# Table stage of a state-space, attention and expert kernel: high powers by doubling in PSUM, low roundings on ScalarE, table products re-dealt between VectorE and GpSimd

**Trace summary.** How to read it: one execution, slowest core, us unless ns; L and a number is a source line. 1 busy time by engine, 2 the same in 40 slices (tenths; PEclk the granted TensorE clock), 3 DMA queues, 4 the chain that set the end, 5 groups by cost and what they waited for, 6 DMA issues and landing times.

```text
span 1143.7 us, 22893 instructions
## 1 busy us (share of the span) xinstructions
PE 1000.6 (87%) x6818; PEld 603.9 (53%) x6912; DVE 933.1 (82%) x2359; ACT 730.1 (64%) x1191; POOL 422.5 (37%) x618
## 2 busy tenths in 40 slices
PE   0006999948999999999999999999999999999997
PEld 0005899824555555555555555555555555555553
DVE  8998999845888887888888888888888888888875
ACT  5403666645666666767777767676677667666753
POOL 1675666563333333333333333333333333333321
PEclk9999999979999999999999999999999999999999
DMA  1001222191010001110000001100000000000001
GB/s 33 0 0 38 64 65 66 43 119 28 29 38 37 37 37 46 48 44 37 37 37 37 37 37 42 41 37 37 37 37 37 37 37 37 37 37 37 37 22 44
DMA packets 34417, 45.19 MB, mean 40 GB/s; under 512 B 12640, under 2 KB 22240, under 8 KB 34400
## 3 DMA queue, kind: packets, MB, share of 16 engines
q1 hardware_dynamic: 24912, 41.84, 10.1%
q0 software_dynamic: 9488, 3.15, 2.5%
HBM read 15.09 MB, written 16.78 MB: 28 GB/s over the span
## 4 chain that ended last, share of the span: by engine, by line
PE 54%; ACT 8%; issue 8%; DVE 6%; POOL 4%; POOLq 0%; ACTq 0%; DVEq 0%
PE bank L64 12%; PE bank L758 10%; PE bank L704 5%; PE bank L779 5%; PE bank L705 5%; PE bank L706 5%; PE bank L670 4%; PE bank L671 4%; PE bank L672 4%; ACT yt L845 3%; ACT x_hi L868 2%; DVE stats L939 2%; ACT p_hi L850 2%; POOL scale L627 2%; PE bank L742 1%
## 5 line engine op out<-in xcount | busy, mean ns | idle before, releaser
L758 PE MATMUL bank<-up,yt 128*128 128x512 bf16 x961 | 232.9, 379 | 3.4
L625 POOL TENSOR_SCALAR scale<-moments 128x1 f32<-128x1 f32 x128 | 28.5, 223 | 524.9 <-DVE moments L942 522.0
L492 PE MATMUL mix<-p,q 128*128 128x128 f32 x512 | 103.8, 285 | 102.6 <-DVE q L449 102.6
L758 PEld LDWEIGHTS bank<-up,yt 128*128 128x128 f16 x1024 | 98.8, 98 | 100.0 <-DVE hidden L999 0.6
L999 DVE SCALAR_TENSOR_TENSOR hidden<-bank,gates,silu 128x128 bf16<-128x128 f32 x512 | 140.7, 343 | 1.6 <-ACT silu L855 1.5
L492 PEld LDWEIGHTS mix<-p,q 128*128 128x128 f32 x512 | 79.2, 195 | 108.0 <-issue 107.9
L850 ACT ACTIVATE p_hi<-bank 128x512 f16<-128x512 f32 x128 | 76.1, 595 | 83.3 <-PE bank L64 79.3
L779 PE MATMUL bank<-down,hidden_t 128*128 128x512 bf16 x481 | 114.6, 379 | 3.4 <-DVE hidden_t L1007 1.7
L855 ACT ACTIVATE silu<-bank 128x512 f32<-128x512 f32 x128 | 76.4, 597 | 55.8 <-PE bank L758 55.5
L959 DVE TENSOR_TENSOR p_lo<-bank,p_hi 128x512 f16<-128x512 f32 x128 | 88.2, 689 | 18.2 <-ACT p_hi L850 17.1
L704 PE MATMUL bank<-p_hi,xt_hi 128*128 128x512 f16 x256 | 98.3, 384 | 2.8 <-ACT x_hi L868 0.5
(11 more groups left out here) (152 smaller groups left out, 2213.2 us busy)
## 6 DMA issues: line engine op xcount, KB each, us to landing
out<-h_t SPq DMA_DIRECT2D x64, 256.0 KB, 2.0
h<-h_t SPq DMA_DIRECT2D x31, 512.0 KB, 2.9
c<-in_c SPq DMA_DIRECT2D x128, 64.0 KB, 2.2
up<-in_w POOLq DMA_DIRECT2D x16, 128.0 KB, 4.4
down<-in_w POOLq DMA_DIRECT2D x1, 1024.0 KB, 10.3
h_t<-in_log_dt SPq DMA_DIRECT2D x1, 128.0 KB, 3.2
h_t<-in_w_imag SPq DMA_DIRECT2D x2, 64.0 KB, 2.7
h_t<-in_log_w_real SPq DMA_DIRECT2D x2, 64.0 KB, 2.5
```

The lines of the kernel that those rows point to most:

```text
L492: last = nc.tensor.matmul(PS[2 * p + s][:, h * P:(h + 1) * P], W[term][s][:, h, :, :].rearrange("p a1 a0 -> p (a1 a0)"), W["p"][p][:, :, s ...
L758: last = mm(F[2 * half + w][:], W["yt"][:, c, 0, k, :], W["up"][:, k, half, w, :], start=(k == 0), stop=(k == LC - 1))
```

**Timings so far.**

| what | us |
|---|---|
| median of the kernel | 1143.88 |
| profiled execution, its own time | 1145.49 |
| profiled execution, span | 1143.7 |
| VectorE has the angle in turns and the magnitudes' exponent (L208 ends) | 13.84 |
| ScalarE: 27 Exp rows of 256 (L281), from 13.50 | 8.38 |
| ScalarE: Abs of 2,816 elements per partition (L289) / Sin of 2,816 (L295) | 2.54 / 2.63 |
| ScalarE: Abs of 4,096 (L289) / Sin of 4,096 (L295) | 3.62 / 3.69 |
| VectorE: rounding of one row (L214) / fraction of one row (L218), mean | 0.21 / 0.34 to 0.42 |
| VectorE: subtraction over 4,096 elements (L216) | 2.29 |
| VectorE: one-row product, chained, start to start (L243 to L247) | 0.46 |
| VectorE: reciprocal (L242) | 1.75 |
| VectorE starts the expm1 part (L224) / ends v (L254) | 32.75 / 64.07 |
| VectorE: low sines, 4,096 elements (L260), from 64.22 | 7.04 |
| ScalarE starts the first work of `mix_tokens` (L403) | 93.20 |
| TensorE's first matmul (L492) | 96.54 |

**Computes.**

```python
dt = jnp.exp(log_dt)                            # (256,)
w = -jnp.exp(log_w_real) + 1j * w_imag          # (256, 64)
dtA = w * dt[:, None]
K = dtA[:, :, None] * jnp.arange(L)             # L = 512
Cm = Cc * (jnp.exp(dtA) - 1.0) / w
K = jnp.einsum('chn,hnl->chl', Cm, jnp.exp(K))
return 2 * K.real
...
h = h + _L0_attn_ref(_layernorm(h, axis=-1))
h = h + _L0_ffn_ref(_layernorm(h, axis=-1), ...)
```

**Patch.** The eight high rows are no longer each made by angle and magnitude. Only three powers (16, 32 and 64) are; v stands in row 0 of two PSUM tiles, and three doublings (rows 0 to 0, 1, then 0 to 3, then 0 to 7) multiply the rows that are there by one such power. The last doubling writes its sums to the high tables in SBUF, and ScalarE copies the first four rows there. The roundings of the low rows move from VectorE to ScalarE (15 rows, as row 0 is set to 1 and 0 by memsets), and the low rows are handled in two parts (7 and 8 rows). VectorE works on the factor v before it makes the low fractions. GpSimd has only the low cosines and the coarse rows to multiply.

```diff
@@ -79,12 +79,13 @@
     N = D["w_imag"].shape[0]
     M = T["coarse_b"].shape[1] + 1
-    POWERS = [a0 for a0 in range(FINE_LO)] + [FINE_LO * a1 for a1 in range(FINE // FINE_LO)] \
+    DOUBLINGS = (FINE // FINE_LO).bit_length() - 1
+    POWERS = [a0 for a0 in range(FINE_LO)] + [FINE_LO << j for j in range(DOUBLINGS)] \
         + [FINE * m for m in range(1, M)]
     HI0 = FINE_LO
-    CO0 = HI0 + FINE // FINE_LO
+    CO0 = HI0 + DOUBLINGS
     ALL = len(POWERS)
-    LO_HALF = FINE_LO // 2
+    LO_HALVES = (slice(1, FINE_LO // 2), slice(FINE_LO // 2, FINE_LO))
     def by_power(table):
         return T[table][:].rearrange("p h a -> p a h")
@@ -99,12 +100,14 @@
     decay_ready = sem("decay_ready")
     lo_turns = sem("lo_turns")
     hi_turns = sem("hi_turns")
+    lo_whole = sem("lo_whole")
     sines_ready = sem("sines_ready")
-    waves_ready = sem("waves_ready")
+    hi_cos_ready = sem("hi_cos_ready")
+    hi_sin_ready = sem("hi_sin_ready")
+    lo_cos_ready = sem("lo_cos_ready")
+    lo_sin_ready = sem("lo_sin_ready")
     abs_ready = sem("abs_ready")
-    v_known = sem("v_known")
-    sin_v_ready = sem("sin_v_ready")
-    hi_scaled = sem("hi_scaled")
+    first_half = sem("first_half")
     with nc.Block() as block:
@@ -142,28 +145,17 @@
             G.tensor_copy(T["expert_ids"][:], T["ids_int"][:]).then_inc(consts_set, 1)
             G.memset(T["minus_half"][:], -0.5).then_inc(consts_set, 1)
             G.memset(T["quarter"][:], 0.5 * HALF_TURN).then_inc(consts_set, 1)
-
-
-            pool.wait_ge(waves_ready, 1)
-            hi = slice(HI0, CO0)
-            G.tensor_tensor(T["cosine"][:, hi, :], T["cosine"][:, hi, :], T["size"][:, hi, :], ALU.mult)
-            G.tensor_tensor(T["frac"][:, hi, :], T["frac"][:, hi, :], T["size"][:, hi, :], ALU.mult).then_inc(hi_scaled, 1)
+            G.memset(T["round"][:], ROUND).then_inc(consts_set, 1)
+            G.memset(by_power("lo_cos")[:, 0, :], 1.0)
+            G.memset(by_power("lo_sin")[:, 0, :], 0.0)
+
+
+            for n, some in enumerate(LO_HALVES):
+                pool.wait_ge(lo_cos_ready, n + 1)
+                G.tensor_tensor(by_power("lo_cos")[:, some, :], T["cosine"][:, some, :], T["size"][:, some, :], ALU.mult)
             co = slice(CO0, ALL)
             G.tensor_tensor(T["coarse_a"], T["cosine"][:, co, :], T["size"][:, co, :], ALU.mult)
             G.tensor_tensor(T["coarse_b"][:], T["frac"][:, co, :], T["size"][:, co, :], ALU.mult)
-
-            def low_cosines(some):
-                G.tensor_tensor(by_power("lo_cos")[:, some, :], T["cosine"][:, some, :], T["size"][:, some, :], ALU.mult)
-
-            pool.wait_ge(waves_ready, 2)
-            low_cosines(slice(0, LO_HALF))
-
-            pool.wait_ge(hi_scaled, 1)
-            pool.wait_ge(v_known, 1)
-            for to, v in (("sin_vi", "vi"), ("sin_vr", "vr")):
-                G.tensor_tensor(T[to], T["frac"][:, hi, :], T[v][:].unsqueeze(1).to_broadcast([P, CO0 - HI0, H]), ALU.mult)\
-                    .then_inc(sin_v_ready, 1)
-            low_cosines(slice(LO_HALF, FINE_LO))
         @block.vector
         def _(dve):
@@ -209,15 +201,17 @@
             V.sem_inc(angle_ready, 1)
-            for first, end, done in ((HI0, ALL, hi_turns), (0, HI0, lo_turns)):
-                for i in range(first, end):
-                    last = V.tensor_scalar(T["whole"][:, i, :], turns, float(POWERS[i]), ROUND, ALU.mult, ALU.add)
-                step(last)
-                step(V.tensor_scalar(T["whole"][:, first:end, :], T["whole"][:, first:end, :], ROUND, None, ALU.subtract))
-                for i in range(first, end):
+            def fractions(some, done):
+                step(V.tensor_scalar(T["whole"][:, some, :], T["whole"][:, some, :], ROUND, None, ALU.subtract))
+                for i in range(some.start, some.stop):
                     last = V.scalar_tensor_tensor(out=T["frac"][:, i, :], in0=turns, scalar=float(POWERS[i]),
                                                   in1=T["whole"][:, i, :], op0=ALU.mult, op1=ALU.subtract)
                 last.then_inc(done, 1)
+
+            for i in range(HI0, ALL):
+                last = V.tensor_scalar(T["whole"][:, i, :], turns, float(POWERS[i]), ROUND, ALU.mult, ALU.add)
+            step(last)
+            fractions(slice(HI0, ALL), hi_turns)
             y, e = T["y"][:], T["e"][:]
@@ -247,28 +241,45 @@
             step(V.tensor_tensor(t, er, wi, ALU.mult))
             step(V.tensor_tensor(gi, gi, t, ALU.add))
             lo, hi = slice(0, N), slice(N, P)
-            vr, vi = T["vr"], T["vi"]
-            step(V.scalar_tensor_tensor(out=vr[lo, :], in0=gr[lo, :], scalar=2.0, in1=d[lo, :], op0=ALU.mult, op1=ALU.mult))
-            step(V.scalar_tensor_tensor(out=vi[lo, :], in0=gi[lo, :], scalar=-2.0, in1=d[lo, :], op0=ALU.mult, op1=ALU.mult))
-            step(V.scalar_tensor_tensor(out=vr[hi, :], in0=gi[hi, :], scalar=2.0, in1=d[hi, :], op0=ALU.mult, op1=ALU.mult))
-            step(V.scalar_tensor_tensor(out=vi[hi, :], in0=gr[hi, :], scalar=2.0, in1=d[hi, :], op0=ALU.mult, op1=ALU.mult))
-
-            V.sem_inc(v_known, 1)
-
-
-            dve.wait_ge(waves_ready, 2)
-            step(V.tensor_tensor(by_power("lo_sin"), T["frac"][:, 0:HI0, :], T["size"][:, 0:HI0, :], ALU.mult))
-
-
-            dve.wait_ge(hi_scaled, 1)
-            co = T["cosine"][:, HI0:CO0, :]
-            for to, v in (("hi_a", vr), ("hi_b", vi)):
-                step(V.tensor_tensor(T[to], co, v[:].unsqueeze(1).to_broadcast([P, CO0 - HI0, H]), ALU.mult))
-            dve.wait_ge(sin_v_ready, 1)
-            V.tensor_tensor(T["hi_a"], T["hi_a"], T["sin_vi"], ALU.subtract)
-            dve.wait_ge(sin_v_ready, 2)
-            V.scalar_tensor_tensor(out=T["hi_b"], in0=T["hi_b"], scalar=-1.0, in1=T["sin_vr"],
-                                   op0=ALU.mult, op1=ALU.subtract)
+            xa, xb = T["x_re"], T["x_im"]
+            step(V.scalar_tensor_tensor(out=xa[lo, 0, :], in0=gr[lo, :], scalar=2.0, in1=d[lo, :], op0=ALU.mult, op1=ALU.mult))
+            step(V.scalar_tensor_tensor(out=xb[lo, 0, :], in0=gi[lo, :], scalar=2.0, in1=d[lo, :], op0=ALU.mult, op1=ALU.mult))
+            step(V.scalar_tensor_tensor(out=xa[hi, 0, :], in0=gi[hi, :], scalar=2.0, in1=d[hi, :], op0=ALU.mult, op1=ALU.mult))
+            step(V.scalar_tensor_tensor(out=xb[hi, 0, :], in0=gr[hi, :], scalar=-2.0, in1=d[hi, :], op0=ALU.mult, op1=ALU.mult))
+
+
+            for n, some in enumerate(LO_HALVES):
+                dve.wait_ge(lo_whole, n + 1)
+                fractions(some, lo_turns)
+
+
+            twos = slice(HI0, CO0)
+            dve.wait_ge(hi_cos_ready, 1)
+            step(V.tensor_tensor(T["turn_cos"], T["cosine"][:, twos, :], T["size"][:, twos, :], ALU.mult))
+            dve.wait_ge(hi_sin_ready, 1)
+            step(V.tensor_tensor(T["turn_sin"], T["frac"][:, twos, :], T["size"][:, twos, :], ALU.mult))
+
+
+            for j in range(DOUBLINGS):
+                k = 1 << j
+                cos = T["turn_cos"][:, j:j + 1, :].to_broadcast([P, k, H])
+                sin = T["turn_sin"][:, j:j + 1, :].to_broadcast([P, k, H])
+                was, now = slice(0, k), slice(k, 2 * k)
+                more_re, more_im = T["more_re"][:, was, :], T["more_im"][:, was, :]
+                step(V.tensor_tensor(xa[:, now, :], xa[:, was, :], cos, ALU.mult))
+                step(V.tensor_tensor(more_re, xb[:, was, :], sin, ALU.mult))
+                step(V.tensor_tensor(xb[:, now, :], xb[:, was, :], cos, ALU.mult))
+                step(V.tensor_tensor(more_im, xa[:, was, :], sin, ALU.mult))
+                last = j == DOUBLINGS - 1
+                to_re, to_im = (T["hi_a"], T["hi_b"]) if last else (xa, xb)
+                step(V.tensor_tensor(to_re[:, now, :], xa[:, now, :], more_re, ALU.add))
+                step(V.tensor_tensor(to_im[:, now, :], xb[:, now, :], more_im, ALU.subtract))
+            V.sem_inc(first_half, 1)
+
+
+            for n, some in enumerate(LO_HALVES):
+                dve.wait_ge(lo_sin_ready, n + 1)
+                V.tensor_tensor(by_power("lo_sin")[:, some, :], T["frac"][:, some, :], T["size"][:, some, :], ALU.mult)
         @block.scalar
         def _(act):
@@ -277,23 +288,38 @@
             S.activation(T["decay"][:], T["decay"][:], ACT.Exp).then_inc(decay_ready, 1)
             act.wait_ge(re_ready, 1)
-            for i in range(ALL):
+            for i in range(1, ALL):
                 S.activation(T["size"][:, i, :], T["re"][:], ACT.Exp, scale=float(POWERS[i]))
             act.wait_ge(angle_ready, 1)
             S.activation(T["s"][:], T["rad"][:], ACT.Sin)
             S.activation(T["sh"][:], T["rad"][:], ACT.Sin, scale=0.5).then_inc(sines_ready, 1)
-            act.wait_ge(consts_set, 7)
-            for n, (turns, part) in enumerate(((hi_turns, slice(HI0, ALL)), (lo_turns, slice(0, HI0)))):
-                act.wait_ge(turns, 1)
```

(48 more changed lines are left out.)

**Outcome.** The kernel now needs 2.4% less time.

The kernel after took 1116.92 us, the median of four runs (1115.91 to 1117.85), against 1143.89 us for the kernel before in the same session: a ratio of 0.9763 with a 95% interval of 0.9746 to 0.978, so 27.0 us less. The profiled execution after took 1117.56 us, its span is 1115.7 us, and the granted clock is 0.990 (0.992 before).

A forecast was written before the change was run, and what follows sets the result against it. The prediction took VectorE's path through the serial tables stage as the bound: its durations summed to an end at 66.3 us instead of 92.9, 26.6 us less, with the rest unchanged. It forecast 1117 us, range 1111 to 1123.5.

The forecast's parts named there:

- every microsecond on VectorE's path counts: In the tables, a serial stage ending at 92.9 us: VectorE sets that end, so each microsecond saved comes off the total.
- an operation with a PSUM operand is not held up: On VectorE beside a running GpSimd: such an operation is not delayed, 768 elements taking 0.97 us.
- the doublings: On VectorE in the tables: 18 operations with PSUM operands, free of GpSimd, 14.5 us, to 62 us.
- the turning products: On VectorE in the tables: two of 768 elements meet GpSimd's first low-cosine product, ending near 47.5 us rather than 43.5.
- The rest of the VectorE path up to there: On VectorE in the tables: angle at 13.8 us, fractions 4.5, expm1 6.2, complex factor 9.6, low fractions 7.4, to 41.6.
- the low sines would take 4.3 us alone: Last on VectorE's path in the tables: run alone, 4.3 us instead of 7.04, to 66.3 us.
- what follows the tables is unchanged and moves with it: After the tables: everything stays the same and starts earlier by the stage's 26.6 us.
- the sum of 26.6 us: The tables stage as a whole: its end moves from 92.9 to 66.3 us, 26.6 us shorter.
- The slower ending: In attention: the shifted mix meets TensorE's lower clock some 60 us more, costing about 30, near 1147 us; slower 0.01.

**Why the prediction was right, and where its steps missed.**

**The main cause.** The kernel is 27.0 us faster mostly because VectorE is no longer held up by GpSimd's products in SBUF while it computes exp(dtA) - 1 (the expm1 part) on the way to the factor v, and because little is left for GpSimd to do behind v. The expm1 part took 21.8 us before and 6.2 us after, 15.6 of the 24.1 us by which the tables became shorter. With five useless GpSimd products put back beside it, it took 18.3 us and the kernel 1131.39 us; the token mix began 13.7 us later, 12.1 us of which lie in that part and 1.5 us in a GpSimd memset ahead of it that the edit also needed. A further 6.9 us are VectorE's roundings and fractions of rows: about half for five high rows fewer (7.7 to 4.35 us), the rest for the low rows (11.05 to 7.46 us), whose roundings ScalarE now makes. The products behind v gave 1.5 us.

**That every microsecond on VectorE's path counts.** Right in the kernel after: with the 15 low roundings given back to VectorE, the mix started 3.4 us later and the ratio to the old kernel rose from 0.9763 to 0.9793, which is 3.4 us. It does not hold for every order of the work, as the old kernel with later products shows below.

**That an operation with a PSUM operand is not held up.** Right: the doublings' 256-element operations took 0.43 us beside a GpSimd product of 4.89 us. With the two doubling tiles in SBUF the first three took 4.66, 1.91 and 1.91 us and the kernel took 1123.96 us. The Trainium skill, "SBUF — State Buffer", section "Who interferes with whom", states that a VectorE instruction with two SBUF inputs contends with a GpSimd instruction that reads SBUF, and one with at most one SBUF input, outside the 2-port modes, does not. The traces agree in the doublings: 4.66 against 0.43 us for the same product. They do not show it for every operation with two SBUF inputs: the first turning product began 0.23 us after a GpSimd product and still took 0.95 us, and only the next was held.

**That the turning products (the three powers' waves times magnitudes, 768 elements each) would meet GpSimd's first low-cosine product.** Right, and well sized, though only the second was held (4.66 us, the first 0.95); they ended at 47.28 us, forecast 47.5 us. The rest of the VectorE path up to there and the doublings (14.5 us forecast, 14.7 us measured) were right as well.

**That the low sines would take 4.3 us alone.** Wrong, the largest mis-sized term: they took 6.64 us with GpSimd idle. I sized them by a product that is written without gaps (2.28 us for 2,048 elements), took the rest of their 7.04 us in the kernel before for a hold by GpSimd, and left out that they are written 16 elements apart. The 7.04 us for 4,096 elements are 1.72 ns an element, as much as the 1.73 ns with GpSimd idle, so there was no hold. Written without gaps, in a layout that the mix does not expect, they took 4.23 us. The Trainium skill, "SBUF — State Buffer", section "Door 1: The DMA port swizzle", says that each access that crosses to a new 16-byte line of SBUF pays a penalty, so four fp32 elements are the free stride. The traces agree as far as they go: 1.73 ns an element at a stride of sixteen, 1.10 ns at a stride of one; no run here tries a stride of four.

**That what follows the tables is unchanged and moves with it.** Wrong by about as much on the other side. Of the 27.0 us only 24.1 us lie in the tables; GpSimd entered the tower after a wait of 6.15 us in place of 8.31, and the rest, some 0.7 us, lies in the mix and the tower. The old kernel with eight idle memsets more for GpSimd waited 6.16 us and took 3.8 us less than without them, so a few more GpSimd instructions are enough. That the longer wait was for a load of instructions, which only the kernel before has there, is inferred from its place. That the sum of 26.6 us came so close to 27.0 us is thus luck, two misses that cancel: the tables gave 2.5 us less than I counted, the rest 2.9 us more.

**Why the change has two halves.** In the old kernel, with GpSimd's products only put behind v, VectorE had v 15.9 us earlier, and the mix started 0.9 us later than before. So freeing VectorE in expm1 is not enough by itself. The change also takes four of GpSimd's large products away and lets the doublings run beside those that remain; the second of these is shown by the run with the doubling tiles in SBUF (the mix began 7.3 us later), the first is argued, as no run puts those four products back behind v in the new kernel.

**The slower ending.** The prediction's way to a slower kernel was that the mix, moved to an earlier time, would leave attention at TensorE's lower clock for some 60 us more. It did not: the granted clock was 0.88 over the 70 us from 230 us on before, and 0.88 over the 72 us from 204 us on after, with stretches at the lower level in both (0.50 from 236 to 240 us before and from 209 to 213 us after); over the whole execution it was 0.992 and 0.990.

**What to carry to other kernels.**

When a short VectorE operation takes as long as the GpSimd instruction that ends just before it, VectorE is being held, and work given to GpSimd can cost VectorE nearly its whole length (here five products of 14.16 us in all cost it 12.1 us); put one of VectorE's operands in PSUM, or let GpSimd work only while they are there. Moving the hold away is worth its length only if the work that caused it doesn't become the path itself: add up both engines' work behind the last dependence first. And before an "alone" time is taken from another row, compare the write stride, not only the number of elements.

**What the runs showed that I had not expected.**

- Where VectorE is held, one operation passes for each GpSimd instruction: in the experiment with the doublings in SBUF three operations of 0.43 us stood beside three GpSimd products, and each ended 0.3 us after one of them.
- A GpSimd memset, which has no input, held VectorE as well: a conversion of 256 elements with one SBUF input took 1.54 us beside a memset of 2,048 elements (1.80 us), 0.71 us beside one of 256 elements in the kernel after, and 0.29 us in the kernel before, with no memset beside it.
- It goes both ways: a GpSimd product of 2,048 elements took 4.49 us with VectorE idle, and 11.23 us where a VectorE product of 7.05 us had started 0.06 us ahead.
- The hand-off between two blocks of the program can change with the number of instructions ahead of it: GpSimd's gap was 8.31 us in the old kernel, with a load of instructions behind the end of the mix, and 6.16 us with eight memsets added and no load there.
